# Projections between two layers moved from two chunks behind the MLP to one chunk behind it

### What is the reference?

```
x = layernorm(x + attention0(x))      # rope, 4 key/value groups
x = layernorm(x + ffn0(x))            # h = gelu(x @ w1 + b1); h @ w2 + b2, hidden 512
x = layernorm(x + attention1(x))      # q = x @ Wq, k = x @ Wk, v = x @ Wv, 16 heads
x = layernorm(x + ffn1(x))            # gated, two more hidden layers
# attention: scores = q k^T / sqrt(8), masked; probs = softmax(scores); probs @ v; @ Wo + bo
```

### Which lines change?

The value projection of layer 1 goes to the bank `OT` instead of `ST` 0, and the out product of the layer-0 MLP to `ST` 2 (which the query projection also uses) instead of `MX`, so `MX` is free for max blocks. TensorE then does, for each chunk c: hidden products of c, out product of c, the transpose of chunk c-1, projections of c-1. Before, it ran the hidden products of chunk c+1 ahead of the out product of c, and the projections two chunks behind the out product. The six max blocks of chunk 0 stand between and ahead of the hidden products of the last chunk, instead of after the third projection; two blocks of chunk 1 stand ahead of the last projection. On ScalarE `split` is divided: the second parts (`split_rest`) of a chunk come after the first two Gelus of a later chunk. On VectorE `project1(c - 1)`, which ends with `third_part` (it waits for that second part), comes before `normalise` in chunks 1 and 2, and the maxima of chunk 0 come next. The row maxima of chunk 0 (`max_rows`) go to the start of the attention.

```diff
--- before.py
+++ after.py
@@ -133,6 +133,7 @@
 
 
 START_DONE = start_done()
+EARLY_MAX = MAX_END[0] + BUFS
 START_ROWS_AT = {1: (0, 1), STEP0[2] - 3: (0, 2)}
 OUT_STEP = TURN + 1
 
@@ -247,7 +248,7 @@
             return (half[1], None) if L else (bank_of[(5 * c + 2) % 8], bank_of[(5 * c + 3) % 8])
 
         def v_bank(L, c):
-            return ST[:, 0, :] if L else bank_of[(5 * c + 4) % 8]
+            return OT[:, :] if L else bank_of[(5 * c + 4) % 8]
 
         def w(name, k=0, n=None):
             at, width = OFF[name]
@@ -542,11 +543,11 @@
                     pool.wait_ge(s_cst, 6 + c)
             first_values(0)
             attention(0, "bo")
-            for step in range(NC + 2):
+            for step in range(NC + 1):
                 if step < NC:
                     powers(1, step)
-                if step >= 2:
-                    split_keys(1, step - 2)
+                if step >= 1:
+                    split_keys(1, step - 1)
             first_values(1)
             attention(1, "bo1")
             for c in range(NC):
@@ -560,6 +561,7 @@
                 xt = XT[:, c * CH:(c + 1) * CH]
                 if L:
                     pe.wait_ge(s_xt, NC + c + 1)
+                    pe.wait_ge(s_yr, NC + min(c + 2, NC))
                     pe.wait_ge(s_rq, n)
                 elif c == 0:
                     pe.wait_ge(s_w1, 32)
@@ -575,8 +577,7 @@
                 mm.then_inc(s_proj, 1)
                 if L:
                     pe.wait_ge(s_rk, n)
-                    if c == 0:
-                        pe.wait_ge(s_hr, KH * NC)
+                    pe.wait_ge(s_hr, KH * min(c + 2, NC))
                 elif c:
                     pe.wait_ge(s_uq, c)
                 plain, swapped = k_banks(L, c)
@@ -584,10 +585,6 @@
                 if L == 0:
                     mm = pe.matmul(swapped, w("Wks"), xt, start=True, stop=True)
                 mm.then_inc(s_proj, 1)
-                if L:
-                    pe.wait_ge(s_took, n)
-                    if c == 0:
-                        pe.wait_ge(s_yr, NC)
                 for i in range(TPC):
                     mm = pe.matmul(v_bank(L, c)[:, i * P:(i + 1) * P], XT[:, c * CH + i * P:c * CH + (i + 1) * P],
                                    w("Wv1" if L else "Wv"), start=True, stop=True)
@@ -706,10 +703,10 @@
                     step(L, g, u, more, new)
 
             def attention(L):
-                for b in range(MAX_END[0] if L else 0, START_DONE[0]):
+                for b in range(EARLY_MAX if L else 0, START_DONE[0]):
+                    if b == MAX_END[0] + BUFS:
+                        max_rows(L, 0, 0)
                     max_block(L, 0, b)
-                    if b == MAX_END[0] + BUFS - 1:
-                        max_rows(L, 0, 0)
                 steps(L, 0, 0, CUT, new=True)
                 for g in range(QUADS - 1):
                     steps(L, g, CUT, NSTEP)
@@ -770,45 +767,66 @@
                 pe.wait_ge(s_ln, ln + 1)
                 pe.wait_ge(s_xt, ln)
                 c = ln % NC
+                if NC < ln < 2 * NC:
+                    pe.wait_ge(s_took, ln)
                 for i in range(TPC):
                     mm = pe.transpose(OT[:, i * P:(i + 1) * P], X[:, TPC * c + i, :], w("ident"))
                 mm.then_inc(s_xtp, 1)
 
             def out_product(ln, slot, weight):
                 c = ln % NC
-                pe.wait_ge(s_yr, ln - 1)
+                if ln < 2 * NC:
+                    pe.wait_ge(s_yr, ln)
+                    if c >= 2:
+                        pe.wait_ge(s_rq, ln - 1)
+                    bank = ST[:, 2, :]
+                else:
+                    pe.wait_ge(s_yr, ln - 1)
+                    bank = MX[:, c % 2, :]
                 for i in range(TPC):
                     for k in range(KH):
-                        mm = pe.matmul(MX[:, c % 2, i * P:(i + 1) * P], hid[:, slot, k, i * P:(i + 1) * P],
+                        mm = pe.matmul(bank[:, i * P:(i + 1) * P], hid[:, slot, k, i * P:(i + 1) * P],
                                        w(weight, k, D), start=(k == 0), stop=(k == KH - 1))
                 mm.then_inc(s_y, 1)
 
             def mlp0_and_project():
 
+                def hidden(c, blocks=()):
+                    pe.wait_ge(s_xt, c + 1)
+                    for m in range(KH):
+                        n = KH * c + m
+                        if n >= 2:
+                            pe.wait_ge(s_hr, n - 1)
+                        if c >= 2 and m == 1:
+                            pe.wait_ge(s_rk, NC + c - 1)
+                        pe.matmul(half[n % 2], w("W1", m, P), XT[:, c * CH:(c + 1) * CH], start=True, stop=True)\
+                          .then_inc(s_ha, 1)
+                        if blocks and m:
+                            max_block(1, 0, blocks[m - 1])
+                    if blocks:
+                        max_block(1, 0, blocks[KH - 1])
+
+                def out(c):
+                    pe.wait_ge(s_hr, KH * (c + 1))
+                    out_product(NC + c, c, "W2")
+
                 pe.wait_ge(s_ate, NT)
-                for step in range(NC + 3):
-                    if step < NC:
-                        pe.wait_ge(s_xt, step + 1)
-                        for m in range(KH):
-                            n = KH * step + m
-                            if n >= 2:
-                                pe.wait_ge(s_hr, n - 1)
-                            pe.matmul(half[n % 2], w("W1", m, P), XT[:, step * CH:(step + 1) * CH],
-                                      start=True, stop=True).then_inc(s_ha, 1)
-                    if step == 1:
-                        channels(NC - 1)
-                    if 1 <= step <= NC:
-                        pe.wait_ge(s_hr, KH * step)
-                        out_product(NC + step - 1, step - 1, "W2")
-                    if 2 <= step <= NC + 1:
-                        channels(NC + step - 2)
-                    if step >= 3:
-                        project(1, step - 3)
-                    if step == NC + 1:
-
-                        pe.wait_ge(s_yr, 2 * NC)
-                        for b in range(MAX_END[0]):
+                hidden(0)
+                channels(NC - 1)
+                out(0)
+                for c in range(1, NC):
+                    if c == NC - 1:
+                        pe.wait_ge(s_yr, NC)
+                        for b in range(BUFS):
                             max_block(1, 0, b)
+                    hidden(c, range(BUFS, BUFS + KH) if c == NC - 1 else ())
+                    out(c)
+                    channels(NC + c - 1)
+                    project(1, c - 1)
+                channels(2 * NC - 1)
+                for b in range(MAX_END[0], EARLY_MAX):
+                    max_block(1, 0, b)
+                project(1, NC - 1)
 
             def mlp1():
                 pe.wait_ge(s_ate, 2 * NT)
@@ -862,9 +880,8 @@
             def split(L, c):
 
                 n = NC * L + c
-                which = ((uq, rq, q_parts, s_uq, s_rq, s_q1, s_q2, s_qst, SCALE),
-                         (uk, rk, k_parts, s_uk, s_rk, s_k1, s_k2, s_kst, 1.0))
-                for i, (u, _, parts, ready, _, one, _, landed, scale) in enumerate(which):
+                which = ((uq, q_parts, s_uq, s_q1, s_qst, SCALE), (uk, k_parts, s_uk, s_k1, s_kst, 1.0))
+                for i, (u, parts, ready, one, landed, scale) in enumerate(which):
                     if L:
                         act.wait_ge(s_proj, 3 * n + i + 1)
                         src = (q_banks(L, c), k_banks(L, c))[i][0]
@@ -878,7 +895,11 @@
                     act.wait_ge(s_proj, 3 * n + 3)
                     act.activation(V[:, TPC * c:TPC * (c + 1), :, :].rearrange("p n h d -> p (n h d)"), v_bank(L, c),
                                    ACT.Copy).then_inc(s_took, 1)
-                for _, r, parts, _, rest, _, two, _, _ in which:
+
+            def split_rest(L, c):
+
+                n = NC * L + c
+                for r, parts, rest, two in ((rq, q_parts, s_rq, s_q2), (rk, k_parts, s_rk, s_k2)):
                     act.wait_ge(rest, n + 1)
                     act.activation(parts[n % 2][:, 1, :], r[:, n % 2], ACT.Copy).then_inc(two, 1)
 
@@ -930,19 +951,27 @@
                     keep_attention(L, tile)
 
             def mlp0_and_split():
-                for step in range(NC + 3):
-                    if step < NC:
-                        for m in range(KH):
-                            n = KH * step + m
-                            act.wait_ge(s_ha, n + 1)
-                            act.activation(hid[:, step, m, :], half[n % 2], ACT.Gelu,
-                                           bias=w("b1", m, 1)).then_inc(s_hr, 1)
-                    if step == 1:
-                        keep_channels(NC - 1)
-                    if 2 <= step <= NC + 1:
-                        keep_channels(NC + step - 2)
-                    if step >= 3:
-                        split(1, step - 3)
+
```

(50 more changed lines are left out.)

### What did one profiled run look like?

How to read it: one execution, slowest core, us unless ns; L and a number is a source line. 1 busy time by engine, 2 the same in 40 slices (tenths; PEclk the granted TensorE clock), 3 DMA queues, 4 the chain that set the end, 5 groups by cost and what they waited for, 6 DMA issues and landing times.

```text
span 1113.5 us, 19845 instructions
## 1 busy us (share of the span) xinstructions
PE 981.2 (88%) x7264; PEld 374.9 (34%) x7264; DVE 782.8 (70%) x1078; ACT 697.4 (63%) x1368; POOL 166.5 (15%) x323
## 2 busy tenths in 40 slices
PE   6487889989999899895788899899989999999996
PEld 3222323232232324373222332323323233445544
DVE  5988899988888873347978889898899923301302
ACT  2144788877787878743346878778888877412210
POOL 6211102112110221312100121112102211000000
PEclk9558999999999999998659999999999989999998
DMA  6650101011010000007100010100100000000000
GB/s 207 219 202 1 38 17 30 16 31 37 2 44 24 16 1 1 1 30 233 45 2 23 22 38 16 31 23 16 45 16 23 2 1 1 0 1 1 19 1 19
DMA packets 38027, 41.55 MB, mean 37 GB/s; under 512 B 4272, under 2 KB 36272, under 8 KB 37808
## 3 DMA queue, kind: packets, MB, share of 16 engines
q1 hardware_dynamic: 36080, 32.72, 9.3%
q10 hardware_dynamic: 1856, 7.61, 1.9%
HBM read 26.29 MB, written 13.63 MB: 36 GB/s over the span
## 4 chain that ended last, share of the span: by engine, by line
PE 66%; DVE 22%; issue 6%; ACT 3%; DMA 1%; SPq 1%; POOL 0%; DVEq 0%; POOLq 0%; ACTq 0%
PE OT L669 21%; DVE maxp L1058 17%; PE ST L651 15%; PE ST L845 10%; PE MX L616 7%; PE MX L622 2%; PE MX L782 2%; PE MX L731 2%; ACT mrow L888 1%; PE ST L796 1%; ACT work L911 1%; PE ST L834 1%; PE ST L572 1%; PE ST L633 1%; DVE X L1102 1%
## 5 line engine op out<-in xcount | busy, mean ns | idle before, releaser
L911 ACT ACTIVATE work<-ST 128x512 f32<-128x512 f32 (+1 forms) x1152 | 577.4, 577 | 186.1 <-PE ST L651 182.4
L1058 DVE TENSOR_REDUCE maxp<-MX 128x2 f32<-128x1024 f32 (+2 forms) x576 | 640.1, 1161 | 75.0 <-PE MX L622 41.2
L669 PE MATMUL OT<-work,Vq 128*32 128x512 f32 (+3 forms) x2560 | 306.0, 561 | 1.9 <-POOL work L480 1.9
L616 PE MATMUL MX<-Kn,Qn 48*128 48x512 bf16 (+3 forms) x768 | 180.4, 377 | 57.6 <-DVE maxp L1058 50.1
L651 PE MATMUL ST<-Qn,Kn 51*128 51x512 bf16 (+3 forms) x768 | 212.2, 364 | 8.2 <-ACT mrow L888 3.7
L616 PE MATMUL MX<-Kr,Qr 48*128 48x512 bf16 (+3 forms) x512 | 122.9, 377 | 27.5 <-DVE maxp L1058 27.4
L651 PE MATMUL ST<-Qr,Kr 51*128 51x512 bf16 (+3 forms) x512 | 140.2, 363 | 3.7 <-ACT work L911 1.5
L651 PEld LDWEIGHTS ST<-Qn,Kn 51*128 51x128 bf16 x768 | 59.6, 98 | 160.6 <-ACT work L911 117.0
L845 PE MATMUL ST<-work,W 128*128 128x512 f32 x256 | 110.2, 592 | 0.0
L477 POOL TENSOR_TENSOR waited<-mhalf 128x4 f32<-128x4 f32 x96 | 19.0, 198 | 517.1 <-ACT work L911 517.1
L622 PE MATMUL MX<-tri 64*128 64x128 bf16 (+1 forms) x1024 | 88.6, 214 | 0.0
(11 more groups left out here) (103 smaller groups left out, 600.9 us busy)
## 6 DMA issues: line engine op xcount, KB each, us to landing
Kr<-k_all SPq DMA_DIRECT2D x64, 96.0 KB, 2.3
Qn<-q_all SPq DMA_DIRECT2D x48, 96.0 KB, 2.3
Kn<-k_all SPq DMA_DIRECT2D x48, 96.0 KB, 2.3
W<-pack ACTq DMA_DIRECT2D x1, 3658.0 KB, 14.3
q_all<-O SPq DMA_DIRECT2D x8, 384.0 KB, 2.6
k_all<-O SPq DMA_DIRECT2D x8, 384.0 KB, 3.3
q_all<-O SPq DMA_DIRECT2D x8, 256.0 KB, 3.0
k_all<-O SPq DMA_DIRECT2D x8, 256.0 KB, 3.3
```

The costliest lines, as they stand in the source:

```text
L616: mm = pe.matmul(dst[h], Q[rows, a, at + i * P:at + (i + 1) * P], K[rows, a, k * CH:k * CH + width], start=True, stop=k < c)
L669: mm = pe.matmul(OT[32 * j:32 * j + 32, t0:CH], Vq[:, tile, j, :], probs[:, u % SLOTS, j, col:col + CH - t0], start=(tile == 0), stop=(u i ...
L911: act.activation(probs[:, u % SLOTS, j, 0:WIDTH[u]], ST[:, fill % RING, 0:WIDTH[u]], ACT.Exp).then_inc(s_exp, 1)
L1058: dve.reduce_max(maxp[:, c % 2, heads, k].rearrange("p (a h) -> p h a", h=2), MX[:, 2 * (b % BUFS):2 * (b % BUFS) + 2, 0:pairs * width].re ...
```

### How long did it take before?

| | |
|---|---|
| median of 3 runs | 1111.26 us (1108.46 to 1115.69) |
| the profiled execution, its own time | 1115.28 us |
| its span | 1113.5 us |
| TensorE (PE) busy | 981.2 us, 88% of the span |
| VectorE (DVE) busy | 782.8 us, 70% |
| ScalarE (ACT) busy | 697.4 us, 63% |
| GpSimd (POOL) busy | 166.5 us, 15% |
| chain that ended last | PE 66%, DVE 22%, issue 6%, ACT 3% |

### What was expected?

VectorE's maxima were taken to set the pace: the last projection 6.5 us later, less 2.2 us for two blocks done by then, about 4 us late. Predicted 1114.5 us, range 1106 to 1122, no change by the 1% bound.

### What happened to the run time?

The edit hardly moved the run time (+0.46%).

The changed kernel takes 1116.57 us (median of 20 runs), the kernel before 1111.53 us (median of 20 runs beside it): a ratio of 1.0046 with a 95% interval of 1.0024 to 1.0068, so about 5 us slower (2.7 to 7.6). Ratios and intervals here come from the single runs and can differ from the quotient of two medians; one of these 20 runs (1127.68 us) ran in a slower state and is left out of them. The profiled execution took 1120.06 us, its span is 1118.3 us. The profile's busy times and its chain by engine are almost those of before: no engine does more work.

What follows compares the result with a forecast made beforehand.

Steps and rivals of the forecast that it cites:

- the long wait: Last chunk: third max block waits for VectorE's first reduce, behind third part and layernorm; about 4.2 us of idle TensorE.
- The sum: Last projection ends near 528 us; 6.5 us less 2.2 for two max blocks leaves chunk 1's maxima about 4 us late.
- The waits: TensorE's gaps up to the last projection: some 13 us in the changed kernel against 8 before.
- The rest: TensorE's work without gaps, from hidden products, out products, transposes, projections and early max blocks: about 49 us.
- the saving: Without gaps the last projection would end near 516 us, some 6 us earlier, with two max blocks done by then.
- the short waits: TensorE's handovers: out product 0.9 to 1.4 us, projection about 0.9, first transpose about 1.2.
- The half clock: Gaps halve the granted clock during the last out product and two projections, 10 us of work; strongest way to clearly slower.
- the bad case: Clearly slower: half clock, and the loads of chunk 1 late as well; about 1124 us; slower by over 1% 0.08.
- the likely one: No change by the 1% bound, leaning slower: 1114.5 us, chance 0.88 of within 1%.
- slow tail: The outcome slower by over 1%, chance 0.08, reached if the granted clock halves and chunk 1's loads come late.

Runs made afterwards that it cites:

- the wait was cut to 1.94 us: Changed kernel, but VectorE does the reduces of max blocks 0 and 1 ahead of the third part of chunk 1: 1114.56 us, ratio 1.0019 to the kernel before.

### Why was the prediction right?

Times "after the MLP's start" are counted from the first hidden product of the layer-0 MLP in each profiled execution.

**The main cause.** The change makes the kernel about 5 us slower (ratio 1.0046, 1.0024 to 1.0068) mainly because of one wait that it creates. In the last chunk TensorE's third max block needs a bank that VectorE frees by its first reduce, and VectorE's program has the third part of chunk 1 (which waits for ScalarE's second part, behind two Gelus) and a layernorm ahead of that reduce. TensorE stood still for 4.50 us, and the two hidden products behind the wait took 2.08 us each instead of 1.13. With the first three reduces ahead of the third part and the layernorm behind the reduces, and TensorE's order unchanged, the wait and the slow products were gone, the maxima of chunk 1 went on 7.0 us sooner, and the kernel took 1109.90 us, ratio 0.9998 (0.9973 to 1.0023): the lateness was gone.

**That the long wait would come, and its size: right.** It was forecast at 4.2 us from the durations of a Gelu, a third part and a layernorm; it measured 4.50. The layernorm took 1.96 us here and not the 1.11 that was counted, so the other terms came shorter, and the sum is closer than its terms. It ran beside GpSimd's subtraction for the keys' third part (1.15 us), as the layernorms at 497.71 and 504.78 us of the kernel before had done, which took 1.96 us too; the forecast read the one at 488.74, which ran without it. The GPSIMD Engine Reference of the Trainium skill says in section 1, Specifications, that GpSimd's SBUF interfaces are shared with VectorE, and that contention arises with VectorE instructions in a 2-port perf mode or with two SBUF inputs. That the layernorm is slower beside GpSimd agrees: moved behind the reduces, away from the subtraction, it took 1.11 us. Whether it is an instruction of either kind no run here shows.

**The sum: right, in part by luck.** The forecast was that the last projection ends some 6 us later, that two blocks (2.2 us) are done by then, and that the maxima of chunk 1 are about 4 us late. Measured: 62.1 against 55.7 us after the MLP's start, 2.35 us for the two blocks, 63.9 - 57.5 - 2.35 = 4.1 us late. (The time that was stated, 1114.5 us, adds only 3.2 us of these 4 to the median known then, 1111.26.) The waits were forecast at some 13 us in all; TensorE's listed waits are 1.06 + 0.78 + 0.69 + 1.07 + 0.69 + 1.10 + 4.50 + 0.69 + 0.78 + 1.09 = 12.45 us. The rest was forecast at 49 us and is 62.13 - 12.45 = 49.68, but that is luck: it holds the slow products behind the standstill, which the forecast had not counted. With the long wait removed the rest was 55.13 - 7.78 = 47.35 us, so the work had been put too high by about as much as the lower clock cost. Two readings of the kernel before were off as well. Its waits were put at 8 us, where its own 49 leaves 55.7 - 49 = 6.7 and the trace lists 0.23 + 3.80 + 1.75 + 0.71 + 0.44 + 0.39 = 7.32. And only two of its transposes waited for a layernorm (0.23 and 3.80 us); the last projection stood behind the waits for reduces.

**The rest of the order does not gain without the early maxima.** With the projections alone one chunk behind, and the six max blocks back where they were, the kernel took 1114.45 us, ratio 1.0042 (1.0016 to 1.0068). The out product of the last chunk then began 38.5 us after the MLP's start and not 48.4, but the six reduces (5.8 us in the kernel before) stood between two projections again, and the last projection ran at the lower clock, 5.9 us instead of 3.2. What else eats the saving is read from the traces and was not run by itself: the short waits. With the long wait removed, the others still sum to about 7.8 us, and the last projection ends at 55.1 us after the MLP's start, against 55.7 before, with two max blocks more behind it.

**The half clock: kept for the bad case, but it came in the likely one.** The forecast had the granted clock fall only in its slow tail. It fell behind the 4.50 us of standstill, to 0.56 of full speed in the mean of the next 6 us, that is mostly 1.2 GHz, and was back at 2.4 GHz for the out product. The page TensorE: Matmul & The Clock Gate of the Trainium skill says in Part 1 that throttled is the default state of the array's clock and that activity releases it. The trace agrees: the hidden product behind the standstill takes 2.08 us, the same product without it 1.13. Not so further on: from 90 to 95 us after the MLP's start TensorE was busy for 4.71 of 5 us in the changed kernel, and the granted clock stayed at 0.50. Where the wait was cut to 1.94 us and stood later, the lower level fell on the out product, 5.47 us instead of 3.84.

**What was missed: the row maxima.** The forecast did not follow SyncE's queue. Its program has the row maxima of chunk 0 behind the load of chunk 2 and the store of chunk 3; the rows were ready at 534.58 us and issued at 541.55, so the first score waited 2.85 us for the rows and VectorE idled 2.33 us behind it. In the kernel before the first score did not wait. So by VectorE's first reduce of chunk 2 the changed kernel is 6.5 us late (80.6 against 74.2 us after the MLP's start) and not 4. That the copies of attention sums are then 4.0 us late, as the forecast said, is luck: the two profiled executions had a different clock in between. With the rows put ahead in SyncE's queue the first score came 3.0 us sooner and that reduce 2.2 us sooner, and the ratio fell from 1.0046 to 1.0026 (0.9996 to 1.0055); with the long wait removed too, the reduce came 2.2 us sooner again and the ratio fell from 0.9998 to 0.9978 (0.9951 to 1.0006). Both steps are about 2 us and the intervals overlap, so that cost is likely and not settled by the times. The predicted time was 1114.5 us, the measured 1116.57; that difference is of this size, though the measured time is itself uncertain by 2 us.

**What stays open.** How much the reorder gains once both waits are gone: 1108.73 us, ratio 0.9978, with an interval that still holds 1. For some 60 us after the first maxima the clock changes between its levels in every kernel here (0.50 to 1.00 in stretches of 5 us), and what is won or lost there differs from one profile to the next; the copies of attention sums hold that in them. Whether the lower clock could be kept away there was not tried.

### What carries over to other kernels?

When a consumer's work is moved ahead into a stretch of another engine, walk through the program of the engine that frees the buffer: what stands ahead of the first freeing instruction there, and what that waits for, decides how long the producer stands still. Count also the transfers that stand behind the moved work in an in-order queue. And fill the place between a product and the step that needs its result: where one chunk's next work comes directly behind, a handover costs 0.35 to 1.1 us here, and ten of them, about 7.8 us, are as dear as the waits of the kernel before, 7.3 us.

### What did the runs show of the hardware?

A standstill of TensorE of 4.50 us cost more than itself: each of the two hidden products behind it took 2.08 us, where the same product took 1.13 us without it; and one of 1.94 us was followed by an out product of 5.47 us instead of 3.84. The same layernorm on VectorE took 1.11 us alone and 1.96 us beside a GpSimd subtraction of 1.15 us, in every run here.
